# All column tiles of the attention probabilities transposed by DMA, and scores in two PSUM sets

**Profiler page.** One profiled execution on the slowest core, in us unless ns is written; L12 is line 12 of the kernel. 1 busy time (PEld: TensorE's weight loads), 2 busy tenths in 40 slices (PEclk: granted clock), 3 DMA queues, 4 the chain that ended last, 5 costly groups with the idle time before them and its releaser, 6 DMA issues.

```text
span 1918.8 us, 32371 instructions
## 1 busy us (share of the span) xinstructions
PE 1709.5 (89%) x10408; PEld 997.2 (52%) x10409; DVE 1266.9 (66%) x2684; ACT 869.7 (45%) x1278; POOL 694.8 (36%) x690
## 2 busy tenths in 40 slices
PE   0899989984899998899999979999998999999987
PEld 0344434441456666454667645466665454666643
DVE  7787787873656658654567675566558564666764
ACT  2311111122455556444566554365555444555642
POOL 4001112113544326524452472354327443432352
PEclk7899999996899999999999999999999999999998
DMA  5000000003233334201443330043234102433321
GB/s 167 23 1 0 0 0 0 0 0 93 78 76 78 65 62 96 69 2 27 82 92 59 75 94 18 3 98 74 56 67 97 53 1 44 85 59 69 56 75 49
DMA packets 252930, 102.73 MB, mean 54 GB/s; under 512 B 215128, under 2 KB 244578, under 8 KB 252774
## 3 DMA queue, kind: packets, MB, share of 16 engines
q1 hardware_dynamic: 251810, 99.31, 23.0%
q10 hardware_dynamic: 964, 1.51, 0.3%
HBM read 43.18 MB, written 5.18 MB: 25 GB/s over the span
## 4 chain that ended last, share of the span: by engine, by line
PE 47%; DVE 9%; issue 6%; ACT 5%; POOL 4%; DMA 2%; SPq 1%; DVEq 0%; POOLq 0%; ACTq 0%
PE psA L1495 8%; PE ps L64 5%; PE ps L65 5%; PE ps L66 5%; PE psA L64 4%; PE psA L66 4%; PE psA L65 4%; DVE pr L1297 2%; PE psB L64 2%; PE psB L65 2%; PE psB L66 2%; PE psB L1529 2%; ACT pr L1134 2%; DVE x L1339 1%; POOL wstage L1001 1%
## 5 line engine op out<-in xcount | busy, mean ns | idle before, releaser
L1014 POOL TENSOR_TENSOR p<-pr,p 128x640 f16<-128x640 f32 x160 | 224.1, 1402 | 476.6 <-ACT p L1150 471.9
L1495 PE MATMUL psA<-qk 128*128 128x512 f16 (+3 forms) x1440 | 282.9, 340 | 25.0 <-DVE small L1297 11.7
L1134 ACT ACTIVATE pr<-pr,small 128x1250 f32<-128x1250 f32 (+1 forms) x160 | 214.0, 1338 | 187.7 <-DVE small L1297 187.5
L1297 DVE CUSTOM_DVE_ANT_0 pr<-psA,edges 128x1250 f32<-128x1250 f32 (+1 forms) x160 | 232.8, 1455 | 65.2 <-PE psA L1495 51.3
L64 PE MATMUL ps<-pT,v 128*128 128x256 f16 (+3 forms) x800 | 217.1, 271 | 24.3 <-DVE oT L1327 16.7
L393 DVE TENSOR_SCALAR oh_src<-iota,ids 128x1250 f16<-128x1250 f16 x352 | 191.7, 545 | 70.3 <-PE p_cnt L573 33.6
L573 PE MATMUL p_cnt<-oh_src,oh_dst 128*128 128x512 f16 (+1 forms) x1056 | 210.4, 344 | 27.6 <-DVE oh_dst L395 27.5
L1495 PEld LDWEIGHTS psA<-qk 128*128 128x128 f16 (+1 forms) x1440 | 140.6, 100 | 158.8 <-DVE small L1297 23.4
L66 PE MATMUL ps<-pT,v 128*128 128x256 f16 (+3 forms) x800 | 216.4, 270 | 0.0
L65 PE MATMUL ps<-pT,v 128*128 128x256 f16 (+3 forms) x800 | 216.3, 270 | 0.0
L573 PEld LDWEIGHTS p_cnt<-oh_src,oh_dst 128*128 128x128 f16 x1056 | 88.2, 98 | 147.0 <-DVE oh_dst L395 84.9
(11 more groups left out here) (271 smaller groups left out, 3785.5 us busy)
## 6 DMA issues: line engine op xcount, KB each, us to landing
wstage<-in_m_w SPq DMA_DIRECT2D x64, 128.0 KB
wstage<-in_w_cond SPq DMA_DIRECT2D x32, 128.0 KB
pT<-in_wv SPq DMA_DIRECT2D x32, 128.0 KB, 2.4
pT<-in_wo SPq DMA_DIRECT2D x32, 128.0 KB, 2.7
wstage<-in_wq SPq DMA_DIRECT2D x24, 128.0 KB
wstage<-in_wk SPq DMA_DIRECT2D x24, 128.0 KB
x_scratch<-x SPq DMA_DIRECT2D x1, 2560.0 KB, 8.4
pT<-p SPq DMA_TRANSPOSE x160, 3.4
```

The costliest lines, as they stand in the source:

```text
L1014: pool.tensor_tensor(p16[:, n % 2, 1, :], pr[:, n % 2, HALF_T * P:NPAD], p16[:, n % 2, 0, :], ALU.subtract).then_inc(p16_lo, 1)
L1134: act.activation(pr[0:r, n % 2, 0:N], pr[0:r, n % 2, 0:N], ACT.Exp, bias=small[0:r, n % 8, 0:1], scale=-1.0, accum_out=small[0:r, n % 8, 1 ...
L1297: dve.tensor_tensor_reduce(out=pr[0:r, n % 2, 0:N], in0=psA[0:r, 0:N], in1=edges[0:r, s, :], scale=-1.0 / KAPPA, scalar=3e38, op0=ALU.add, ...
L1495: last = pe.matmul(psA[0:r, lo:hi], qk[:, 0, i, s * P:s * P + r], qk[:, 1, j, lo:hi], start=part == 0, stop=part == 2)
```

**Timings so far.**

| | before |
|---|---|
| time, median of 3 | 1915.21 us (1912.79 to 1915.37) |
| the profiled execution, its own time | 1920.65 us |
| its span | 1918.8 us |
| TensorE matmul busy | 1709.5 us, 89% |
| VectorE busy | 1266.9 us, 66% |
| ScalarE busy | 869.7 us, 45% |
| GpSimd busy | 694.8 us, 36% |
| mean granted TensorE clock | 0.974 |
| DMA queue q1, share of the 16 engines | 23.0% |

**Computes.**

```python
q = (x @ wq + bq).reshape(N, H, Dh) * Dh ** (-0.5)
k = (x @ wk + bk).reshape(N, H, Dh)
v = (x @ wv + bv).reshape(N, H, Dh)
scores = jnp.einsum('ehd,ehd->eh', q[src], k[dst])
smax = jax.ops.segment_max(scores, src, num_segments=N)
ex = jnp.exp(scores - smax[src])
denom = jax.ops.segment_sum(ex, src, num_segments=N)
attn = ex / denom[src]
out = jax.ops.segment_sum(attn[:, :, None] * v[dst], src, num_segments=N)
return out.reshape(N, D) @ wo + bo
```

**Change tried.** The scores of even and odd steps go to psA and psB, the mask is added in place there, and the exponential reads them from there. ScalarE and GpSimd write the high and low halves of all ten column tiles in rows, and two DMAs a step, one for the high half and one for the low half, transpose them into the tiles that `values` reads. TensorE's transposes and their two evictions are gone. `values` comes one step later and takes the products with the high half first, with the low half one step after. The products for v move from before step 0 into steps 0 to 3. A weight load is one or two DMAs instead of four, and is scaled and split by ScalarE and VectorE instead of GpSimd first. Six ticks of the following norm, instead of five, run in the last steps of a block.

```diff
-JOBS_HELD = 2
-JOBS_FIRST = 6 + NT - JOBS_HELD
 JOBS_EARLY = 4
-TICKS_EARLY = 5
+V_STEPS = {0: (1, 2), 1: (3, 4, 5), 2: (6, 7), 3: (8, 9)}
+V_AHEAD = 1
+TICKS_DRAIN = {41: (0, 1), 42: (2,), 43: (3,), 44: (4,), 45: (5,)}
+TICKS_EARLY = 6
+LAG = 4
 
 
...
 def values_at(n):
 
-    if n < 3:
-        return None
-    h, r = divmod(n - 3, NT)
-    g, part = divmod(r, 2)
-    return (h * GROUPS + g, part) if h < H else None
+    G, odd = divmod(n - LAG, 2)
+    return G if odd == 0 and 0 <= G < H * GROUPS else None
 
 
 def output_at(n):
 
-    if n < 5 or n >= 5 + 2 * H * GROUPS:
-        return None
-    return divmod(n - 5, 2)
-
-
-DRAIN = 5 + 2 * H * GROUPS
+    G, i = divmod(n - LAG - 2, 2)
+    return (G, i) if 0 <= G < H * GROUPS else None
+
+
+def stats_at(n):
+
+    at = output_at(n)
+    return () if at is None or at[0] < (H - 1) * GROUPS else (2 * (at[0] % GROUPS) + at[1],)
+
+
+DRAIN = LAG + 2 + 2 * H * GROUPS
 
 
...
+            def turn_high(b, n):
                 G, c = n // 2, (n % 2) * P
                 count = in_register(sp, b * STEPS + n + 1)
                 free = in_register(sp, b * H * GROUPS + G - 1)
                 sp.wait_ge(pool_step, 1)
                 if G >= 2:
                     sp.wait_ge(values_done, free)
+                sp.wait_ge(p16_hi, count)
+                sp.dma_start_transpose(pTv[G % 2][:, 0, :, c:c + P], p16[:, n % 2, 0, :]).then_inc(turned_hi[n % 4], 16)
+
+            def turn_low(b, n):
+                G, c = n // 2, (n % 2) * P
+                count = in_register(sp, b * STEPS + n + 1)
+                sp.wait_ge(pool_step, 1)
                 sp.wait_ge(p16_lo, count)
-                sp.dma_start_transpose(pTd[G % 2][:, :, c:c + P],
-                                       p16[:, n % 2].rearrange("p a c -> p (a c)")).then_inc(turned_rows[n % 4], 16)
+                sp.dma_start_transpose(pTv[G % 2][:, 1, :, c:c + P], p16[:, n % 2, 1, :]).then_inc(turned_lo[n % 4], 16)
 
...
                     if n >= 1:
-                        turn_rows(b, n - 1)
+                        turn_high(b, n - 1)
+                        turn_low(b, n - 1)
...
             def rows_low(b, n):
                 count = in_register(pool, b * STEPS + n + 1)
+                free = in_register(pool, turns(b, n - 2))
                 pool.wait_ge(pool_step, 6)
+                if n >= 2:
+                    pool.wait_ge(turned_lo[(n - 2) % 4], free)
                 pool.wait_ge(p16_hi, count)
-                pool.tensor_tensor(p16[:, n % 2, 1, :], pr[:, n % 2, HALF_T * P:NPAD], p16[:, n % 2, 0, :],
-                                   ALU.subtract).then_inc(p16_lo, 1)
-                if n - 2 in LOADS_STEP or n - 2 in LOADS_NEXT or n in LOADS_STEP or n in LOADS_NEXT:
-                    pool.wait_ge(p16_lo, b * STEPS + n + 1)
+                pool.tensor_tensor(p16[:, n % 2, 1, :], pr[:, n % 2, :], p16[:, n % 2, 0, :], ALU.subtract).then_inc(p16_lo, 1)
 
...
             def exponential(b, n):
                 r = rows(n % NT)
+                if n >= 2:
+                    act.wait_ge(p16_lo, b * STEPS + n - 1)
                 act.wait_ge(masked, b * STEPS + n + 1)
-                act.activation(pr[0:r, n % 2, 0:N], pr[0:r, n % 2, 0:N], ACT.Exp, bias=small[0:r, n % 8, 0:1], scale=-1.0,
+                act.activation(pr[0:r, n % 2, 0:N], scores_bank[n % 2][0:r, 0:N], ACT.Exp, bias=small[0:r, n % 8, 0:1], scale=-1.0,
                                accum_out=small[0:r, n % 8, 1:2]).then_inc(exp_done, 1)
-
-            def transposed(b, n):
-                s = n % NT
-                G, r = n // 2, rows(s)
-                if G >= 2:
-                    act.wait_ge(values_done, b * H * GROUPS + G - 1)
-                act.wait_ge(pT_done, b * STEPS + n + 1)
-                act.activation(pTv[0][G % 2][:, 0, :, (s % 2) * P:(s % 2) * P + r],
-                               psB[:, 0:HALF_T * P].rearrange("p (t c) -> p t c", c=P)[:, :, 0:r], ACT.Copy).then_inc(pT_hi, 1)
 
             def rows_high(b, n):
                 if n >= 2:
-                    act.wait_ge(turned_rows[(n - 2) % 4], b * (STEPS // 4) * 16 + ((n - 2) // 4 + 1) * 16)
+                    act.wait_ge(turned_hi[(n - 2) % 4], turns(b, n - 2))
                 act.wait_ge(exp_done, b * STEPS + n + 1)
-                act.activation(p16[:, n % 2, 0, :], pr[:, n % 2, HALF_T * P:NPAD], ACT.Copy).then_inc(p16_hi, 1)
+                act.activation(p16[:, n % 2, 0, :], pr[:, n % 2, :], ACT.Copy).then_inc(p16_hi, 1)
 
             def values(b, n):
-                G, part = values_at(n) or (0, 0)
-                if part:
+                G = values_at(n - 1)
+                if G is not None:
                     w = sum(rows(2 * (G % GROUPS) + i) for i in range(2))
                     if G:
                         act.wait_ge(out_done, b * STEPS + 2 * G)
...
-                if n >= 2:
-                    dve.wait_ge(p16_lo, b * STEPS + n - 1)
                 dve.wait_ge(scores_done, count)
-                dve.tensor_tensor_reduce(out=pr[0:r, n % 2, 0:N], in0=psA[0:r, 0:N], in1=edges[0:r, s, :],
+                bank = scores_bank[n % 2]
+                dve.tensor_tensor_reduce(out=bank[0:r, 0:N], in0=bank[0:r, 0:N], in1=edges[0:r, s, :],
                                          scale=-1.0 / KAPPA, scalar=3e38, op0=ALU.add, op1=ALU.min,
                                          accum_out=small[0:r, n % 8, 0:1]).then_inc(masked, 1)
 
@@ -1309,19 +1301,11 @@
 
                 m = small[0:rows(n % NT), n % 8, :]
                 dve.wait_ge(inv_done, b * STEPS + n + 1)
-                dve.tensor_tensor(m[:, 3:4], m[:, 3:4], m[:, 2:3], ALU.mult).then_inc(out_scaled, 1)
-
-            def transposed(b, n):
-                s = n % NT
-                G, r = n // 2, rows(s)
-                out = pTv[0][G % 2][:, :, :, (s % 2) * P:(s % 2) * P + r]
-                dve.wait_ge(pT_hi, b * STEPS + n + 1)
-                dve.tensor_tensor(out[:, 1], psB[:, 0:HALF_T * P].rearrange("p (t c) -> p t c", c=P)[:, :, 0:r], out[:, 0],
-                                  ALU.subtract).then_inc(pT_lo, 1)
+                dve.tensor_scalar(m[:, 3:4], m[:, 3:4], m[:, 2:3], None, ALU.mult).then_inc(out_scaled, 1)
 
...
             def scores(b, n):
                 s = n % NT
                 r = rows(s)
                 if s == 0:
-                    pe.wait_ge(job_lo, b * JOBS + job_start(n // NT) + jobs_before(n // NT))
+                    pe.wait_ge(job_lo, b * JOBS + job_start(n // NT) + 6)
                 else:
-                    pe.wait_ge(masked, b * STEPS + n)
+                    if n >= 2:
+                        pe.wait_ge(exp_done, b * STEPS + n - 1)
+                    elif not isinstance(b, int) or b > 0:
+                        pe.wait_ge(exp_done, b * STEPS)
+                bank = scores_bank[n % 2]
                 for part, (i, j) in enumerate(((0, 0), (0, 1), (1, 0))):
                     for lo, hi in COLS:
-                        last = pe.matmul(psA[0:r, lo:hi], qk[:, 0, i, s * P:s * P + r], qk[:, 1, j, lo:hi],
+                        last = pe.matmul(bank[0:r, lo:hi], qk[:, 0, i, s * P:s * P + r], qk[:, 1, j, lo:hi],
                                          start=part == 0, stop=part == 2)
                 last.then_inc(scores_done, 1)
 
-            def values(b, n):
-                if values_at(n) is None:
+            def values_high(b, n):
+                G = values_at(n)
+                if G is None:
                     return
-                G, part = values_at(n)
                 h, g = divmod(G, GROUPS)
                 w = sum(rows(2 * g + i) for i in range(2))
-                if part == 0:
-                    if G:
-                        pe.wait_ge(oT_lo, b * H * GROUPS + G)
-                    else:
-                        pe.wait_ge(job_lo, b * JOBS + job_start(1))
-                    pe.wait_ge(pT_lo, b * STEPS + 2 * G + 2)
-                if part == 1:
-                    for n in (2 * G, 2 * G + 1):
-                        pe.wait_ge(turned_rows[n % 4], b * (STEPS // 4) * 16 + (n // 4 + 1) * 16)
-                tiles = range(part * HALF_T, part * HALF_T + HALF_T)
-                p = pTv[part][G % 2]
-                last = split_matmuls(pe, ps6[:, 0:w],
-                                     [(v[0:rows(d), 0, d, h * P:(h + 1) * P], v[0:rows(d), 1, d, h * P:(h + 1) * P]) for d in tiles],
-                                     [(p[0:rows(d), 0, d % HALF_T, 0:w], p[0:rows(d), 1, d % HALF_T, 0:w]) for d in tiles],
-                                     start=part == 0, stop=part == 1)
-                if part:
-                    last.then_inc(values_done, 1)
-
-            def transpose(b, n):
-                r = rows(n % NT)
-                if n:
-                    pe.wait_ge(pT_lo, b * STEPS + n)
-                pe.wait_ge(exp_done, b * STEPS + n + 1)
-                for d in range(HALF_T):
```

(196 more changed lines are left out.)

45 lines of the change are left out of this document (13 added, 32 removed).

**Estimate beforehand.** The prediction took TensorE to bound the attention steps. From 1915 us it took 95 us for the removed transposes and idle and added 32 us for queueing transfers: 1852 us, between 1805 and 1915.

**Effect.** New time over old: 0.9663, so faster.

The kernel after takes 1852.03 us (median of 4, 1849.99 to 1854.91) against 1915.29 us before in the same comparison; the ratio is 0.9663, with a 95% interval of 0.965 to 0.9676. The profiled execution has a span of 1850.0 us, 68.8 us less than before.

The account below looks back on a forecast made before the run.

Parts of the forecast that it names:

- TensorE bounds the steps, and about 95 us come off it: Attention steps: TensorE busy all 40.00 us; removing the transposes returns 88.7 us of weight loads plus part of 27.1 us idle.
- A step takes 4.35 us before the change and could take 3.8 us after it: Attention steps: about 9.2 transfers in 40 us give 4.35 us each; without transposes a step could run at 3.8.
- The other engines have room: Attention steps: GpSimd's subtraction doubles to about 2.8 us, ScalarE's work makes 2.9 us; both fit the new step.
- The queueing of two transfers costs 0.2 us a step, 32 us: Attention steps: the low half's transfer queues behind the high one; 8.1 us per buffer, used every second step, 4.05 a step.
- The sum, 1852 us: Whole kernel: 1915 us, less 95 for TensorE work and idle removed, plus 32 for queueing transfers.
- The way to the other side: Attention steps: transposing transfers don't overlap, two take 6.8 us a step, ending near 2300 us; any slower result got 0.15.

**Why the prediction was right, and where it was not.**

The main cause of the gain is the TensorE work that the change removes. The steps were bound by TensorE, which before the change was busy for all of a 40 us stretch of them, and its matmul time fell by 82.4 us, from 1709.5 to 1627.1, while the span fell by 68.8 us. Putting five transposes a step back on TensorE and nothing else added 87.6 us of work and took the kernel to 1896.3 us, 42 us more by the ratios to the kernel before. The other third of the gain of 63 us is idle time of TensorE that the rest of the change removed; which part of it did so was not tried.

- **TensorE bounds the steps, and about 95 us come off it.** Right. The term was 88.7 us, the time of the transposes' weight loads, and 6.3 us of idle before them. The transposes put back took 87.6 us, and the 6.5 us of TensorE's idle before them were gone after the change. Other matmuls took 5.2 us more than before: with as many matmuls as before, the kernel with the transposes put back was busy 1714.7 us against 1709.5. So the net fall was 82.4 us. The runs do not show why.
- **A step takes 4.35 us before the change and could take 3.8 us after it.** Both were a little short. The 40 us that were divided by 9.2 transfers hold the scores of only eight steps and run into the next head's projections; in the middle of a head a step took 4.40 us before. After it the steps there took 4.27 us, and 3.89 us with ScalarE's eviction ahead of the exponential.
- **The other engines have room.** Right. GpSimd's subtraction took 2.63 us (2.8 forecast), and ScalarE's exponential, copy and read of the accumulator 1.30, 1.27 and 0.19 us (2.9 forecast for the three). But room in busy time was all that was asked of ScalarE, not the order of its work, and there lies the miss below.
- **The queueing of two transfers costs 0.2 us a step, 32 us.** This step failed. The forecast read 1.9 us of all DMA engines for one transfer, saw that two fill a step of 3.8 us, and charged for it. The share did rise to 0.93 in a stretch of steps, yet no wait of TensorE ended at a transposing transfer, and the median landing was 3.5 us against 3.4. GpSimd did wait for the low half's transfers, 19 us in all, and none of it reached TensorE. Moving one tile of ten in the low half took the share down to 0.53, left the inner heads as long as they were and gained only some 6 us. With ScalarE's eviction put ahead of the exponential the steps ran at 3.89 us under a share of 0.96. The products with v come four steps behind the scores, and that lag covered the transfers: each landed at least 1.2 us before TensorE used it. By the Trainium skill, "Perfetto Trace Analysis", Identifying the Most-Contended Engine, the occupancy of the 16 DMA engines misleads as a measure of what is contended; this trace agrees, with a share of 0.93 and no TensorE wait at a transfer.
- **What stood in its place.** A wait of the output projection for oT, the evicted product with v: 16.7 us before and 47.9 after. ScalarE takes the exponential (1.3 us) before it evicts, before the change and after it. The work of TensorE that had hidden this, an output, the scores and five transposes, 2.8 us, shrank to one step's scores. With the transposes alone put back the wait fell to 13.9 us. Turning exponential and eviction round and changing nothing else gave 1820.6 us, 34 us less. The rest of the new idle is smaller: 9.0 us at the addition to x and 13.0 us in the norms. The first comes with the alternating sets of scores, since it went from 13.2 to 1.5 us with one set. The second lies behind the last scores of the blocks, and no run undid it.
- **The sum, 1852 us, met the measured 1852.03 us**, and this is largely luck: the wrong term of 32 us for the transfers is the size of the growth of the wait for oT, 31.2 us. The rest nearly balanced too. Waits of 36.1 us went (for the mask 11.7, a transfer 7.5, the transposes' eviction 5.9, v and qk before the first scores of a head 11.0), of which the forecast counted some 6 us; 22.0 us of other waits and 5.2 us of matmul time came. The step inside a head was forecast at 3.8 + 0.2 = 4.0 us and measured at 4.27 us in the middle of a head.
- **Where the gain lies** the forecast did not tell apart. A block went from 356.4 to 338.5 us (mean of the first three, from first scores to first scores). Its second and third heads went from 59.2 and 57.8 us to 55.2 and 55.7, 6.1 us of these 17.9 us. TensorE's busy time fell alike in these two heads (10.2 us) and in the rest of the block (10.4 us), but in these heads its idle grew by 4.0 us, and in the rest it fell by 1.3 us.
- **The way to the other side**, transfers that don't overlap and need 6.8 us a step, did not occur: two transfers a step landed within steps of 4.27 and 3.89 us.
- **The second PSUM set** was not priced in the forecast. Undone alone it costs 6 us.

**What to carry to other kernels.**

When a transfer is to carry more, its busy share only says that it might bind; whether it does depends on how much time lies between landing and use, and the list of who waits for whom shows it. When work is taken off the bounding engine, look next at each short chain that the removed work had been covering: here product with v, eviction by two engines, output. In such a chain the order of instructions on an engine that is 45% busy can cost more than its load, and an eviction that the bounding engine needs soon belongs ahead of work that is needed later.

**What the runs showed of the hardware beside that.**

- A transposing DMA of 128 x 1280 halves took 3.4 us from issue to landing in the median with one in a step, and 3.5 us with two in a step of 4.27 us. With the eviction first, the DMA engines moved 171 GB/s at a share of 0.96, weight loads among it. An issue took SyncE 1.36 us (high half) and 1.42 us (low half) in the median.
- The mask with its result in PSUM took 1467 ns and with its result in SBUF 1455 ns; the exponential from PSUM 1.30 us and from SBUF 1.34 us. Keeping the masked scores in PSUM cost VectorE 12 ns a step and saved ScalarE 0.04 us.
- GpSimd's subtraction of 640 columns took 1402 ns and of 1280 columns 2626 ns, so the doubled work cost 1224 ns more.
